# CIN tower with MLP on one core: copies of x in half blocks, whole loads, one more plain group, lookups in two blocks

## The chip, the cores and the metric

The kernel runs on one core of a Trainium2 chip. The metric is the device time of one execution in microseconds. The core has five engines that run their own instruction streams and meet at semaphores: TensorE (PE in the profile), VectorE (DVE), ScalarE (ACT), GpSimd (POOL) and SyncE (SP), which here issues all DMAs but the table lookups.

## What is computed

For 512 samples, 32 fields are looked up in 32 tables (rows of 16 floats). A compressed interaction network of three layers follows, then an MLP of three layers. Cut to what matters:

```python
e = stack([tbl_f[ids[:, f]] for f in range(32)], axis=1)        # (512, 32, 16)
x0 = h = e
for i in range(3):                                              # W0: 128 x 1024; W1, W2: 128 x 2048
    z = (x0[:, :, None, :] * h[:, None, :, :]).reshape(B, F * G, E)
    y = relu(einsum('oc,bce->boe', W[i], z) + b[i][None, :, None])
    x_keep, h = (y[:, :64], y[:, 64:]) if i != 2 else (y, y)
    xs.append(x_keep)
z = sum(concatenate(xs, axis=1), axis=2)                        # (512, 256)
h = maximum(concatenate([z, dense_ctx], axis=1) @ W_top1 + b_top1, 0)
h = maximum(h @ W_top2 + b_top2, 0)
y = h @ W_top3
```

## The kernel before

The 8192 columns (sample times embedding element) are cut into 16 chunks of C = 512 columns, 32 samples each. The three layers of the network are called layer 0, 1 and 2 here; in the code, `layer0` is the first, and the argument `layer` or `l` is 0 for layer 1 and 1 for layer 2. Layers 1 and 2 multiply 32 fields by 64 features: 2048 products, 16 tiles of 128 rows, taken in NG = 8 groups of GT = 2 tiles. A step s does layer 1 of chunk s, layer 0 of chunk s + 1 and layer 2 of chunk s - 1. Steps 0 and 1 are written out, steps 2 to 13 are a loop of three steps per pass, steps 14 to 16 are written out again (`over_steps`).

**Groups.** VectorE makes the products of a group, x_rot times h (`make`, L486). `KINDS` says how a group goes on. Kind P (whole): TensorE multiplies the float32 product by float32 weights, two matmuls (L716, products in `prod`, a ring of three buffers). Kinds S and D (split): ScalarE copies the product rounded to float32r (`high`, L599), the rest is taken by subtraction (`low`), on GpSimd for S (L403) and on VectorE for D (L494), and TensorE does three float32r matmuls per tile, six per group (L726 to L728). Layer 1 has kinds SPSDSSDP, layer 2 SPDSPSDS; `USE` is the order in which TensorE takes the groups. VectorE, ScalarE and GpSimd take them by number. `last_user` tells who used a buffer before, so that its next writer waits for that.

**Layer 0** needs 528 products of pairs of fields: four tiles of x_rot times x_near (L465; x_near is a copy in PSUM of x_still, which holds the 32 fields four times over, made by ScalarE in `bring_near`, L607), and the pairs of shift 16 on 32 rows (L471, matmul L692). ScalarE hands the result on (`hand_on`) as h of layer 1, and stores the kept half (`keep`), whose sums over 16 columns VectorE takes (L501).

**The chunk's data.** GpSimd looks up a chunk in eight indirect DMAs of 128 rows (`look_up`, L393). SP stores the gathered 32 x 512 block three times in a scratch tensor in DRAM (REPS = 3, L299), waits for it (`store_all`), and loads from it x_still (L322) and x_rot: partition block q of 32 gets rows that start at `S0[q] + 2 t` for tile t. That is 32 DMAs of 32 partitions per chunk (`load`, L315). x_rot has three slots, one per chunk in flight. In a loop step GpSimd numbers the rows for chunk s + 2 (L387), does the four S subtractions of layer 1, the eight lookups, and the four S subtractions of layer 2. Part 0 of x_rot (tiles 0 to 5) and part 1 are loaded when VectorE has done its last products with that slot.

At the start SP issues the weights, stores chunk 0 when its lookups have landed, and loads it in pieces. At the end the first MLP layer for 448 samples runs between layer 1 and layer 2 in step 15, the second in step 16, and what the last 64 samples need comes behind layer 2 of chunk 15.

## Time and profile before

| | us |
|---|---|
| median of 3 runs | 551.6 (551.37 to 552.82) |
| the profiled execution | 551.59 |
| its span, first to last instruction | 549.8 |
| TensorE busy | 503.2 (92%) |
| VectorE busy | 440.8 (80%) |
| ScalarE busy | 288.5 (52%) |
| GpSimd busy | 429.1 (78%) |
| mean granted clock of TensorE | 0.966 of 2.4 GHz |

Busy time is the sum of an engine's instructions; it doesn't say which engine the others wait for. A float32 matmul stands in the profile as two passes, each with a weight load (PEld). A matmul's end is modelled, so distances between starts tell more than its duration. The idle time of a row, in brackets, is what the engine waited just before it, with what ended the wait. Lookups are DMA_INDIRECT rows of POOL.

### The profile page before, as it was taken

What the parts mean: (1) busy time and instruction counts of PE and PEld (TensorE: products, weight loads), DVE (VectorE), ACT (ScalarE), POOL (GpSimd) and SP (SyncE); (2) the same over time, 40 slices, a digit from 0 to 9 for tenths busy, and PEclk for the clock granted to TensorE, in tenths of its full rate; (3) what the DMA queues carried; (4) which work ended last, traced back from release to release, by engine and by line L of the source; (5) the groups of instructions that cost most, each with busy time, mean ns of one, the idle gap of its engine ahead of it and who ended that gap; (6) DMA issues with size and microseconds to landing.
All of it is one profiled execution on the core that took longest, in us unless ns stands there. A gap on an engine that the chain in (4) does not pass through costs nothing.

```text
span 549.8 us, 6737 instructions
## 1 busy us (share of the span) xinstructions
PE 503.2 (92%) x1674; PEld 315.3 (57%) x1674; DVE 440.8 (80%) x407; ACT 288.5 (52%) x329; POOL 429.1 (78%) x276
## 2 busy tenths in 40 slices
PE   0486849999999999999999999999999999999997
PEld 0134425666657575757575656566666657574666
DVE  0255457999899979998999999998989898984650
ACT  2033153747484837575665647474747483834531
POOL 6877343889898999989898989898989896752550
PEclk9987787999999999999999999999999999999996
DMA  6579591574939292939585776758493939200000
GB/s 201 126 214 258 139 261 35 130 216 82 251 79 263 55 260 66 261 78 219 124 200 136 170 167 168 175 137 206 109 234 80 255 75 261 92 4 0 1 0 0
DMA packets 55621, 79.54 MB, mean 145 GB/s; under 512 B 11123, under 2 KB 19987, under 8 KB 55478
## 3 DMA queue, kind: packets, MB, share of 16 engines
q1 hardware_dynamic: 51510, 78.31, 56.7%
q0 software_dynamic: 4096, 1.06, 1.8%
q8 instruction: 6, 0.10, 0.1%
q14 instruction: 9, 0.07, 0.0%
HBM read 76.18 MB, written 3.15 MB: 144 GB/s over the span
## 4 chain that ended last, share of the span: by engine, by line
POOL 41%; PE 21%; issue 20%; DMA 9%; SPq 8%; ACT 1%; POOLq 0%; DVE 0%
POOL low_S L403 24%; POOL emb L393 16%; SPq L315 6%; DMA scratch<-emb 5%; DMA emb<-in_tables,rows_sb 3%; PE y L716 2%; PE y L726 2%; PE side L716 2%; PE y L728 2%; PE y L727 2%; PE side L789 2%; SPq L299 2%; PE side L726 1%; PE side L728 1%; PE side L727 1%
## 5 line engine op out<-in xcount | busy, mean ns | idle before, releaser
L403 POOL TENSOR_TENSOR low_S<-rough,high_S 128x1024 fp32r<-128x1024 f32 x128 | 302.7, 2394 | 63.3 <-ACT high_S L599 63.1
L599 ACT ACTIVATE high_S<-rough 128x1024 fp32r<-128x1024 f32 x128 | 134.3, 1056 | 42.6 <-DVE rough L486 39.5
L393 POOL DMA_INDIRECT emb<-in_tables,rows_sb x128 | 123.9, 968 | 37.0 <-issue 36.0
L494 DVE TENSOR_TENSOR low_D<-rough_d,high_D 128x1024 fp32r<-128x1024 f32 x64 | 78.3, 1223 | 29.9 <-ACT high_D L599 29.4
L486 DVE TENSOR_TENSOR rough<-x_rot,side 128x1024 f32<-128x1024 f32 x64 | 77.7, 1213 | 13.6 <-ACT side L568 11.0
L599 ACT ACTIVATE high_D<-rough_d 128x1024 fp32r<-128x1024 f32 x64 | 65.8, 1028 | 32.7 <-PE side L728 23.2
L486 DVE TENSOR_TENSOR rough<-x_rot,h 128x1024 f32<-128x1024 f32 x64 | 77.8, 1215 | 1.7 <-ACT h L568 1.3
L688 PE MATMUL side<-prod,w_sb 128*128 128x512 f32 x128 | 62.0, 629 | 6.8 <-DVE prod L465 6.8
L726 PE MATMUL side<-high_S,w_high 128*128 128x512 f32 x120 | 59.8, 498 | 7.7 <-POOL low_S L403 7.7
L716 PE MATMUL y<-prod,wp_sb 128*128 128x512 f32 x136 | 65.7, 605 | 0.3 <-DVE prod L486 0.3
L568 ACT ACTIVATE kept<-side,cb_sb 64x512 f32<-64x512 f32 x31 | 21.2, 683 | 79.9 <-PE side L728 79.5
L726 PE MATMUL y<-high_S,w_high 128*128 128x512 f32 x136 | 55.7, 410 | 6.8 <-POOL low_S L403 6.8
L716 PE MATMUL side<-prod,wp_sb 128*128 128x512 f32 x120 | 58.0, 607 | 0.0
L727 PE MATMUL y<-low_S,w_high 128*128 128x512 f32 x136 | 53.7, 395 | 0.0
L728 PE MATMUL y<-high_S,w_low 128*128 128x512 f32 x136 | 53.6, 394 | 0.0
L728 PE MATMUL side<-high_S,w_low 128*128 128x512 f32 x120 | 47.5, 396 | 0.0
L727 PE MATMUL side<-low_S,w_high 128*128 128x512 f32 x120 | 47.3, 394 | 0.0
L688 PEld LDWEIGHTS side<-prod,w_sb 128*128 128x128 f32 x128 | 25.5, 202 | 35.2 <-issue 28.6
L726 PE MATMUL y<-high_D,w_high 128*128 128x512 f32 x68 | 40.2, 591 | 3.2 <-DVE low_D L494 3.2
L716 PEld LDWEIGHTS y<-prod,wp_sb 128*128 128x128 f32 x136 | 24.2, 189 | 31.8 <-issue 29.8
L465 DVE TENSOR_TENSOR prod<-x_rot,side 128x1024 f32<-128x1024 f32 x30 | 35.2, 1215 | 7.4 <-ACT side L607 7.4
L486 DVE TENSOR_TENSOR prod<-x_rot,h 128x1024 f32<-128x1024 f32 x32 | 38.8, 1213 | 1.8 <-PE side L716 1.8
(66 smaller groups left out, 683.1 us busy)
## 6 DMA issues: line engine op xcount, KB each, us to landing
x_rot<-scratch SPq DMA_DIRECT2D x508, 128.0 KB, 5.1
x_still<-scratch SPq DMA_DIRECT2D x16, 256.0 KB
scratch<-emb SPq DMA_DIRECT2D x48, 64.0 KB
emb<-in_tables,rows_sb POOLq DMA_INDIRECT x128
x_rot<-in_w_split SPq DMA_DIRECT2D x1, 1536.0 KB, 9.0
x_rot<-in_top SPq DMA_DIRECT2D x2, 512.0 KB
wp_sb<-in_w_plain SPq DMA_DIRECT2D x1, 512.0 KB, 9.7
...
```

What stands on the lines that cost most here:

```text
L315: sp.dma_start(x_rot[F * q:F * q + F, k, t:t + n, :], windows(c, S0[q] + 2 * t, n)).then_inc(done, 16)
L393: nc.gpsimd.indirect_dma_start(out=emb[:, k, j, :], out_offset=None, in_=tables, in_offset=bass.IndirectOffsetOnAxis(ap=rows_sb[:, k, j:j ...
L403: nc.gpsimd.tensor_tensor(low["S"][:, at, :, :], rough[:, slot("rough S", layer, g), :, :], high["S"][:, at, :, :].bitcast(F32), ALU.subtr ...
L465: nc.vector.tensor_tensor(prod[:, slot("P", -1, g), :, :], x_rot[:, k, GT * g:GT * g + GT, :], twice(near), ALU.mult).then_inc(s_made0, 1)
L486: nc.vector.tensor_tensor(dst, x_rot[:, (k - layer) % SLOTS, GT * g:GT * g + GT, :], twice(h[layer][:, :]), ALU.mult).then_inc(s_made[laye ...
L494: nc.vector.tensor_tensor(low["D"][:, at, :, :], rough_d[:, :, :], high["D"][:, at, :, :].bitcast(F32), ALU.subtract).then_inc(s_low["D"][ ...
L599: nc.scalar.activation(high[kind][:, slot(f"parts {kind}", layer, g), :, :], src, ACT.Copy).then_inc(s_high[layer], 1)
L688: mm = nc.tensor.matmul(y[0][:, :], w0_sb[:, GT * g + t, :], prod[:, slot("P", -1, g), t, :], start=g == 0 and t == 0, stop=False)
L716: mm = nc.tensor.matmul(total, wp_sb[:, OF["P"].index((l, g)), t, :], prod[:, slot("P", l, g), t, :], start=start and t == 0, stop=stop an ...
L726: nc.tensor.matmul(total, w_hi, hi, start=start and t == 0, stop=False)
L727: nc.tensor.matmul(total, w_hi, lo, start=False, stop=False)
L728: mm = nc.tensor.matmul(total, w_lo, hi, start=False, stop=stop and t == GT - 1)
```

## The change

Three things are changed, and two follow from them.

1. **Scratch and loads.** A chunk's block is cut into two half blocks of 16 fields. Nine of them stand one under the other in DRAM (BLOCKS = 0 1 1 0 1 0 0 1 0, 144 rows), written by three DMAs, on 128, 64 and 64 partitions, that each repeat their source. Partition p gets rows p, p + 1, ..., p + 15: one contiguous run, so a load of several tiles is one DMA over 128 partitions. x_still is read in four DMAs of 32 rows, at rows 0, 39, 0 and 40. The weights are arranged to match. Layer 0's last product is a fifth tile on all 128 partitions.
2. **Group 7 of layer 2 is whole** (kind P instead of S). TensorE's order of layer 2 becomes 1 2 0 4 3 7 6 5. With seven users of `prod` per step in three buffers, the slot depends on the step.
3. **Lookups** are for chunk s + 3 in every step up to 12, in two blocks of four: behind the subtractions of layer 1 and behind those of layer 2.
4. SP loads chunk c and only then stores chunk c + 1; x_still is loaded between (in the loop) or behind (chunk 2) the two parts of x_rot.
5. The loop over steps is three passes instead of four; steps 11 to 16 are written out.

SP's queue at the start, chunk 0 and the stores of chunk 1. Before (scratch<-emb is a store, x_rot<-scratch a load):

```order
8 L299 DMA scratch<-emb 4x32x128 x2
9 L333 DMA x_still<-scratch 128x1x512
10 L315 DMA x_rot<-scratch 32x2x512 x8
11 L315 DMA x_rot<-scratch 32x512 x4
12 L315 DMA x_rot<-scratch 32x2x512 x4
13 L315 DMA x_rot<-scratch 32x512 x4
14 L299 DMA scratch<-emb 4x32x128 x4
15 L315 DMA x_rot<-scratch 32x2x512 x16
```

After:

```order
7 L296 DMA scratch<-emb 128x3x128
8 L296 DMA scratch<-emb 64x2x128
9 L296 DMA scratch<-emb 64x128
10 L306 DMA x_rot<-scratch 128x1024
11 L302 DMA x_still<-scratch 32x512 x4
12 L306 DMA x_rot<-scratch 128x1536 x2
13 L306 DMA x_rot<-scratch 128x4096
14 L296 DMA scratch<-emb 128x3x128
```

The 36 loads of x_rot of chunk 0, of 32 partitions each, have become 4 of 128 partitions; three stores stand ahead of them instead of two, and x_still is 4 DMAs.

GpSimd in one step of the loop, from the row numbers to those of the next step. Before:

```order
20 L387 TENSOR_TENSOR rows_sb<-ids_sb 128x8
22 L403 TENSOR_TENSOR low_S<-rough,high_S 128x1024
24 L403 TENSOR_TENSOR low_S<-rough,high_S 128x1024
26 L403 TENSOR_TENSOR low_S<-rough,high_S 128x1024
29 L403 TENSOR_TENSOR low_S<-rough,high_S 128x1024
30 L393 DMA emb<-in_tables,rows_sb 128x16 x8
32 L403 TENSOR_TENSOR low_S<-rough,high_S 128x1024
34 L403 TENSOR_TENSOR low_S<-rough,high_S 128x1024
36 L403 TENSOR_TENSOR low_S<-rough,high_S 128x1024
38 L403 TENSOR_TENSOR low_S<-rough,high_S 128x1024
```

After:

```order
24 L376 TENSOR_TENSOR rows_sb<-ids_sb 128x8
26 L392 TENSOR_TENSOR low_S<-rough,high_S 128x1024
28 L392 TENSOR_TENSOR low_S<-rough,high_S 128x1024
30 L392 TENSOR_TENSOR low_S<-rough,high_S 128x1024
33 L392 TENSOR_TENSOR low_S<-rough,high_S 128x1024
34 L382 DMA emb<-in_tables,rows_sb 128x16 x4
36 L392 TENSOR_TENSOR low_S<-rough,high_S 128x1024
38 L392 TENSOR_TENSOR low_S<-rough,high_S 128x1024
40 L392 TENSOR_TENSOR low_S<-rough,high_S 128x1024
41 L382 DMA emb<-in_tables,rows_sb 128x16 x4
```

One subtraction of layer 2 is gone, and four of the eight lookups stand behind layer 2.

The diff, cut to its core:

```diff
-S0 = [0, 8, 1, 9]
 T = F * G // P
 T0 = 4
-TD, QD = 4, 1
-REPS = 3
+
+
+
+HALF = F // 2
+BLOCKS = [0, 1, 1, 0, 1, 0, 0, 1, 0]
+ROWS = HALF * len(BLOCKS)
+FIELD = [HALF * BLOCKS[row // HALF] + row % HALF for row in range(ROWS)]
+assert all({*FIELD[p:p + T], *FIELD[p + G:p + G + T]} == {*range(F)} for p in range(G))
+
+STILL = [0, 39, 0, 40]
...
-KINDS = ["SPSDSSDP", "SPDSPSDS"]
-
-USE = [[1, 0, 3, 2, 4, 7, 5, 6], [1, 2, 0, 3, 4, 6, 5, 7]]
+KINDS = ["SPSDSSDP", "SPDSPSDP"]
+
+USE = [[1, 0, 3, 2, 4, 7, 5, 6], [1, 2, 0, 4, 3, 7, 6, 5]]
...
+STORES = 3
...
-def slot(buf, layer, g):
-
-    return TAKEN[buf[-1]].index((layer, g)) % RING[buf]
-
-
-def last_user(buf, s, edge, layer, g):
-
-    order, ring = TAKEN[buf[-1]], RING[buf]
+def slot(buf, k, layer, g):
+
+    return (len(TAKEN[buf[-1]]) * (k % SLOTS) + TAKEN[buf[-1]].index((layer, g))) % RING[buf]
+
+
+def last_user(buf, s, k, edge, layer, g):
+
+    order = TAKEN[buf[-1]]
     n = order.index((layer, g))
     while True:
-        n -= ring
+        n -= 1
         back, (l, j) = -(n // len(order)), order[n % len(order)]
+        if slot(buf, k - back, l, j) != slot(buf, k, layer, g):
+            continue
         if edge is None or 0 <= edge - back - l < CHUNKS:
             return s - back - l, l, j
...
-            with eng.Fori(0, (STEPS - 5) // SLOTS) as j:
+            with eng.Fori(0, (STEPS - 8) // SLOTS) as j:
                 for s in range(2, 2 + SLOTS):
                     step(j * SLOTS + s, j + s // SLOTS, s % SLOTS, None)
-            for s in range(STEPS - 3, STEPS):
+            for s in range(STEPS - 6, STEPS):
...
-            v = scratch[c, row:row + F, :]
-            return bass.AP(v.tensor, v.offset, [[C, F], [2 * C, tiles], [1, C]])
+            v = scratch[c, row:row + 1, :]
+            return bass.AP(v.tensor, v.offset, [[C, P], [1, tiles * C]])
+
+        def blocks(c, first, apart, times, parts):
+
+            v = scratch[c, HALF * first:HALF * first + 1, :]
+            return bass.AP(v.tensor, v.offset, [[C // Q, parts], [HALF * apart * C, times], [1, C // Q]])
...
+            def store(c, i, k):
 
                 sp.wait_ge(s_gather[k], 16 * JC * (i + 1))
-                store(c, k)
+                rows = emb[:, k, :, :].rearrange("p (a j) e -> p a (j e)", a=1)
+                for part, first, times in ((slice(0, P), 0, 3), (slice(0, G), 5, 2), (slice(G, P), 2, 1)):
+                    n = part.stop - part.start
+                    sp.dma_start(blocks(c, first, 3, times, n),
+                                 rows[part, :, :].to_broadcast([n, times, JC * E])).then_inc(s_store, 16)
+
+            def load_still(c, done):
+
+                for q in range(Q):
+                    sp.dma_start(x_still[F * q:F * q + F, :], scratch[c, STILL[q]:STILL[q] + F, :]).then_inc(done, 16)
+
+            def load(c, k, t0, t1, done):
+
+                sp.dma_start(x_rot[:, k, t0:t1, :].rearrange("p t n -> p (t n)"),
+                             windows(c, t0, t1 - t0)).then_inc(done, 16)
+
+            def fetch(c, k):
 
                 sp.wait_ge(s_store, stored(c))
 
-            def load(c, k, t0, t1, done):
-
-
-                for t in range(t0, t1, GT):
-                    for q in (0, 2, 1, 3):
-                        n = min(GT, t1 - t)
-                        sp.dma_start(x_rot[F * q:F * q + F, k, t:t + n, :],
-                                     windows(c, S0[q] + 2 * t, n)).then_inc(done, 16)
-
-            def fetch(c, i, k, part, prior):
-
-                t0, t1 = ((0, PART), (PART, T))[part]
-                if part == 0:
-                    sp.dma_start(x_still[:, :], still(c)).then_inc(s_x[k][0], 16)
-                if prior:
-
-                    sp.wait_ge(s_made[1], made(c - SLOTS, 1, t1 // GT - 1))
-                load(c, k, t0, t1, s_x[k][part])
-
-
-            sp.wait_ge(s_gather[0], 16 * JC)
-            store(0, 0, range(2))
...
+                sp.wait_ge(s_used[-1], NG0 * c)
+                load_still(c, s_x[k][0])
+                sp.wait_ge(s_made[1], made(c - SLOTS, 1, NG - 1))
+                load(c, k, PART, T, s_x[k][1])
+
+
+            store(0, 0, 0)
 
             sp.wait_ge(s_store, stored(0))
-            sp.dma_start(x_still[:, :], still(0)).then_inc(s_start[0], 16)
             load(0, 0, 0, GT, s_start[0])
+            load_still(0, s_start[0])
             load(0, 0, GT, T0 + 1, s_start[1])
             load(0, 0, T0 + 1, PART_0, s_x[0][0])
-            store(0, 0, range(2, REPS), s_store3)
-
-            sp.wait_ge(s_gather[1], 16 * JC)
-            store(1, 1)
-
-            sp.wait_ge(s_store3, 16)
             load(0, 0, PART_0, T, s_x[0][1])
 
+            store(1, 0, 1)
+
             sp.wait_ge(s_store, stored(1))
+            load(1, 1, 0, PART, s_x[1][0])
 
             sp.wait_ge(s_used[-1], NG0)
-            fetch(1, 0, 1, 0, False)
-            fetch(1, 0, 1, 1, False)
-            store_all(2, 0, 2)
+            load_still(1, s_x[1][0])
+            load(1, 1, PART, T, s_x[1][1])
+            store(2, 0, 2)
+
+            sp.wait_ge(s_store, stored(2))
+            load(2, 2, 0, PART, s_x[2][0])
+
+            sp.wait_ge(s_wlow, 1)
+            load(2, 2, PART, T, s_x[2][1])
+
             sp.wait_ge(s_used[-1], NG0 * 2)
-            fetch(2, 0, 2, 0, False)
-
-            sp.wait_ge(s_wlow, 1)
-            fetch(2, 0, 2, 1, False)
-            with sp.Fori(1, CHUNKS // SLOTS) as i:
+            load_still(2, s_x[2][0])
+            store(3, 1, 0)
+            with sp.Fori(1, (CHUNKS - 1) // SLOTS) as i:
                 for k in range(SLOTS):
 
-                    sp.wait_ge(s_used[-1], NG0 * (i * SLOTS + k))
-                    store_all(i * SLOTS + k, i, k)
-                    fetch(i * SLOTS + k, i, k, 0, True)
-                    fetch(i * SLOTS + k, i, k, 1, True)
-            for c in range(CHUNKS // SLOTS * SLOTS, CHUNKS):
-                sp.wait_ge(s_used[-1], NG0 * c)
-                store_all(c, c // SLOTS, c % SLOTS)
-                fetch(c, c // SLOTS, c % SLOTS, 0, True)
-                fetch(c, c // SLOTS, c % SLOTS, 1, True)
+                    fetch(i * SLOTS + k, k)
+                    store(i * SLOTS + k + 1, i + (k + 1) // SLOTS, (k + 1) % SLOTS)
+            for c in range((CHUNKS - 1) // SLOTS * SLOTS, CHUNKS):
+                fetch(c, c % SLOTS)
+                if c + 1 < CHUNKS:
+                    store(c + 1, (c + 1) // SLOTS, (c + 1) % SLOTS)
...
             def step(s, i, k, edge):
 
-                ahead = 3 if edge == 0 else 2 if edge is None else 0
-                k2 = (k + ahead) % SLOTS
+                c, ahead = s + SLOTS, edge is None or edge + SLOTS < CHUNKS
                 if ahead:
-                    number_rows(s + ahead, k2)
+                    number_rows(c, k)
                 if edge != LAST_STEP:
                     s_groups = [g for l, g in OF["S"] if l == 0]
                     for g in s_groups:
                         if ahead and g == s_groups[-1]:
 
-                            pool.wait_ge(s_rows, s + ahead + 1)
-                        take_low(s, 0, g)
+                            pool.wait_ge(s_rows, c + 1)
+                        take_low(s, k, 0, g)
                 if ahead:
-                    look_up(k2)
+                    look_up(k, range(JC // 2))
                 if edge != 0:
                     for g in [g for l, g in OF["S"] if l == 1]:
-                        take_low(s - 1, 1, g)
+                        take_low(s - 1, k, 1, g)
+                if ahead:
+                    look_up(k, range(JC // 2, JC))
...
-                nc.vector.tensor_tensor(x_still[SHIFT16, :], x_rot[SHIFT16, k, TD, :], near[SHIFT16, :],
-                                        ALU.mult).then_inc(s_made0, 1)
+                nc.vector.tensor_tensor(x_still[:, :], x_rot[:, k, T0, :], near, ALU.mult).then_inc(s_made0, 1)
...
-                nc.tensor.matmul(y[0][:, :], w0d_sb[SHIFT16, :], x_still[SHIFT16, :],
+                nc.tensor.matmul(y[0][:, :], w0_sb[:, T0, :], x_still[:, :],
```

## Rows read from the trace of the kernel before

**Rows 1.** The page, part 1: busy us, share of the span, instructions

```profile
PE 503.2 (92%) x1674; PEld 315.3 (57%) x1674; DVE 440.8 (80%) x407; ACT 288.5 (52%) x329; POOL 429.1 (78%) x276
```

**Rows 2.** Windows: stretch, us, busy PE, PEld, DVE, ACT, POOL; clock, DMA share, GB/s

```profile
230.86:259.76 28.90, 28.38 (x100) 18.23 (x99) 27.10 (x26) 17.34 (x20) 26.59 (x17) 1.00 0.67 156
```

**Rows 3.** Timeline of POOL, one loop step: start, us, instruction, [idle before <-releaser]

```profile
230.86 0.96 POOL L393 DMA_INDIRECT emb<-in_tables,rows_sb  x1 [0.16 <-issue]
232.12 0.94 POOL L393 DMA_INDIRECT emb<-in_tables,rows_sb  x1 [0.31 <-issue]
...
240.57 9.44 POOL L403 TENSOR_TENSOR low_S<-rough,high_S 128x1024 fp32r<-128x1024 f32 x4
...
250.14 9.47 POOL L403 TENSOR_TENSOR low_S<-rough,high_S 128x1024 fp32r<-128x1024 f32 x4
259.76 0.96 POOL L393 DMA_INDIRECT emb<-in_tables,rows_sb  x1 [0.16 <-issue]
```

**Rows 4.** Waits of PE from 144 to 375: us in total, times, longest

```profile
PE y L726 <- POOL low_S L403: 4.4, 8, 0.6
```

**Rows 5.** Timeline of PE: layer 1's ends, and its first groups in steps 14, 15

```profile
92.02 3.59 PE L688 MATMUL side<-prod,w_sb 128*128 128x512 f32 x8
...
235.52 3.59 PE L688 MATMUL side<-prod,w_sb 128*128 128x512 f32 x8
...
455.13 1.88 PE L716 MATMUL side<-prod,wp_sb 128*128 128x512 f32 x4
...
483.20 1.88 PE L716 MATMUL side<-prod,wp_sb 128*128 128x512 f32 x4
...
494.89 0.91 PE L754 MATMUL side<-feat,x_rot 128*128 128x448 f32 x2
```

**Rows 6.** Timeline of PEld: layer 0 with the whole group behind; a whole group

```profile
235.29 0.41 PEld L688 LDWEIGHTS side<-prod,w_sb 128*128 128x128 f32 x2
...
239.04 0.29 PEld L692 LDWEIGHTS side<-x_still,w0d_sb 32*128 32x128 f32 x2 [0.76 <-issue]
240.09 0.30 PEld L716 LDWEIGHTS y<-prod,wp_sb 128*128 128x128 f32 x2 [0.76 <-issue]
...
241.91 0.19 PEld L727 LDWEIGHTS y<-low_D,w_high 128*128 128x128 f32 x1 [0.24 <-issue]
...
252.46 0.41 PEld L716 LDWEIGHTS side<-prod,wp_sb 128*128 128x128 f32 x2
...
254.41 0.19 PEld L727 LDWEIGHTS side<-low_S,w_high 128*128 128x128 f32 x1 [0.24 <-issue]
254.64 0.19 PEld L728 LDWEIGHTS side<-high_S,w_low 128*128 128x128 f32 x1
```

**Rows 7.** Timeline of ACT (first two) and DVE in the same step

```profile
242.57 1.06 ACT L599 ACTIVATE high_S<-rough 128x1024 fp32r<-128x1024 f32 x1 [0.27 <-DVE rough L486]
...
257.45 1.03 ACT L599 ACTIVATE high_D<-rough_d 128x1024 fp32r<-128x1024 f32 x1 [1.98 <-PE side L728]
...
258.51 1.22 DVE L494 TENSOR_TENSOR low_D<-rough_d,high_D 128x1024 fp32r<-128x1024 f32 x1 [1.68 <-ACT high_D L599]
```

**Rows 8.** Timeline of SP's queue at the start

```profile
14.48 1.31 SPq L299 DMA_DIRECT2D scratch<-emb  x2
18.40 0.61 SPq L333 DMA_DIRECT2D x_still<-scratch  x1
19.05 9.48 SPq L315 DMA_DIRECT2D x_rot<-scratch  x20
```

**Rows 9.** Windows: weights loading (first two; rows of 2 and 12 KB), x loading

```profile
3.00:4.00 1.00, 0.00 (x0) 0.00 (x0) 0.00 (x0) 0.00 (x0) 0.72 (x2) 1.00 0.91 330
...
7.00:8.00 1.00, 0.00 (x0) 0.00 (x0) 0.00 (x0) 0.00 (x0) 0.81 (x1) 1.00 0.92 381
...
68.00:80.00 12.00, 6.95 (x25) 4.15 (x23) 5.87 (x6) 5.02 (x7) 4.54 (x2) 0.96 1.04 254
```

**Rows 10.** Timeline of ACT: x_near of chunk 2

```profile
76.99 0.60 ACT L607 ACTIVATE side<-x_still 128x512 f32<-128x512 f32 x1 [5.90 <-DMA x_rot<-scratch]
```

More of the change, by code:

```diff
@@ L74 @@
 assert all(sorted(order) == list(range(NG)) for order in USE)
-assert all(len(TAKEN[buf[-1]]) % n == 0 for buf, n in RING.items())
 EARLY = 3
 SLOTS = 3
+STORES = 3
 STEPS = CHUNKS + 1
 LAST_STEP = STEPS - 1
-assert (STEPS - 5) % SLOTS == 0
+assert (STEPS - 8) % SLOTS == 0
 PART = 6
 PART_0 = 8
-assert max(S0) + 2 * (PART_0 - 1) + F <= 2 * F
 LOTS = [(0, (CHUNKS - 2) * BC), ((CHUNKS - 2) * BC, B)]
@@ L477, in make @@
                 buf = {"P": "P", "S": "rough S", "D": "rough D"}[kind]
-                dst = {"P": prod, "S": rough}[kind][:, slot(buf, layer, g), :, :] if kind != "D" else rough_d[:, :, :]
-                last = last_user(buf, s, edge, layer, g)
+                dst = {"P": prod, "S": rough}[kind][:, slot(buf, k, layer, g), :, :] if kind != "D" else rough_d[:, :, :]
+                last = last_user(buf, s, k, edge, layer, g)
                 if last and kind == "P":
@@ L679, in _, with layer0 @@
         def _(pe):
-            def layer0(c, first):
+            def layer0(c, k, first):
                 if not first:
@@ L691, in layer0, with layer @@
                 pe.wait_ge(s_made0, NG0 * (c + 1))
[L692 removed]
+                nc.tensor.matmul(y[0][:, :], w0_sb[:, T0, :], x_still[:, :],
                                  start=False, stop=True).then_inc(s_used[-1], 1)
[L695 removed]
+            def layer(s, k, l, edge, between=None, at_group=None):
                 c = s - l
@@ L817, in step @@
                 if edge != 0:
-                    layer(s, 1, edge, lambda: mlp3(0), NG // 2 if edge == LAST_STEP else None)
+                    layer(s, k, 1, edge, lambda: mlp3(0), NG // 2 if edge == LAST_STEP else None)
             L0_WITHIN = 5
-            pe.wait_ge(s_w0ready, 3)
+            pe.wait_ge(s_w0ready, 1)
             pe.wait_ge(s_wp, 16)
-            pe.wait_ge(s_store, 16 * 2)
+            pe.wait_ge(s_store, stored(0))
             keep_warm(WARM_BEFORE, y[1])
-            layer0(0, True)
+            layer0(0, 0, True)
             keep_warm(WARM_BETWEEN, y[1])
@@ L844 @@
     p = np.arange(P)
-    shift = np.array(S0)[p // F][:, None] + 2 * np.arange(T)[None, :]
-    f12 = (shift + (p % F)[:, None]) % F
+    field = np.array(FIELD)
+    f12 = field[p[:, None] + np.arange(T)[None, :]]
     pair12 = f12 * G + (p % G)[:, None]
-    r0 = (p % F)[:, None] + 0 * f12[:, :T0]
-    w0 = a["L0_rec_W0"].T
+    r0 = field[np.array(STILL)[p // F] + p % F][:, None] + 0 * f12[:, :T0 + 1]
+    f0 = f12[:, :T0 + 1]
+    lower, upper = np.minimum(r0, f0), np.maximum(r0, f0)
+    pairs, first = np.unique(lower * F + upper, return_index=True)
+    assert len(pairs) == F * (F + 1) // 2
+    none = np.full(r0.size, F * F)
+    at_a, at_b = none.copy(), none.copy()
+    at_a[first] = pairs
+    at_b[first] = np.where((lower == upper).ravel()[first], F * F, (upper * F + lower).ravel()[first])
+    w0 = np.concatenate([a["L0_rec_W0"].T, np.zeros((1, O), np.float32)])
     w1 = np.roll(a["L0_rec_W1"], G, axis=0).T
```

108 lines of the change are left out of this document (43 added, 65 removed).

## The prediction

> **What bounds the kernel now.** I read the page's busy shares first, then a loop step in the windows, then the two engines that fill it, then the start. TensorE is busy 92% of the span, GpSimd 78% [rows 1]. In a loop step, though, both are full: of 28.90 us TensorE works 28.38 and GpSimd 26.59 [rows 2], and GpSimd's missing 2.3 us are the gaps of 0.3 us between its eight lookups (one is shown at 232.12 [rows 3]). Its sequence closes on itself [rows 3]: lookups from 230.86 to 240.57 (9.71 us), four subtractions of layer 2 (9.44), the row numbers (0.13 to the next start), four of layer 1 (9.47), and the next lookup at 259.76. So GpSimd sets the loop step at 28.9 us, and TensorE waits for it once per step, 8 times and 4.4 us in eight steps [rows 4]. TensorE alone needs less: in a step without lookups the first groups of layer 1 stand 28.07 us apart (455.13 and 483.20 [rows 5]). The wait costs more than its 0.55 us because the pipeline refills behind it. So GpSimd's relief is worth at most 28.9 - 28.07 = 0.83 us per step; TensorE is right behind.
>
> I call E(s) the end of layer 1 of chunk s on TensorE. E(1) is 92.02, and E(15) 494.89, where the first MLP matmul starts [rows 5]; between them lie 402.87 us in 14 steps, 12 of them at 28.9. Before E(1) something else rules: ScalarE copies x_still of chunk 2 to x_near only at 76.99, after 5.90 us of waiting for x_rot [rows 10], and E(1) is 15.03 us behind that. The loads of the first three chunks set the start.
>
> **Part 1, TensorE.** A group kept whole takes four passes: first weight load 252.46, second load of the next split group 254.41, less one split pass of 0.23: 1.72 us. A split group is six passes of 0.23, 1.38 us [rows 6]. One group of layer 2 made whole **costs TensorE 0.34 us per step**; it is no relief here. The matmul of x_still on 32 rows becomes one on 128. Before, layer 0 and the whole group behind it, 14 passes, run from 235.29 to 241.91, 6.62 us; at the whole group's rate (0.43 a pass) they would take 14 x 0.43 + 0.23 = 6.25. The rows show why: the weight loads at 239.04 and 240.09 come after 0.76 us idle, others after 0.24 [rows 6]. I take 0.37 us back. Bounds: 0 and 0.37. TensorE's own step stays at 28.07 + 0.34 - 0.37 = 28.04 us.
> The Trainium skill, "TensorE: Matmul & The Clock Gate", Why this matters for your kernels, has a single K=32 matmul take the same time as one of K=128; "TensorEngine Tiling (Array Packing)", Key Properties, has a change of tiling mode drain the array. By the first alone the 0.37 us would not come back and the sum would end 2.5 us later (an estimate); the gaps at 239.04 speak for the second.
>
> **Part 2, GpSimd.** A subtraction less takes 2.36 us from its step: 28.9 - 2.36 = 26.5. It is no longer full, but lookups still stand in a queue ahead of subtractions that TensorE wants, so I follow the tightest of them. With E = 235.52 [rows 5], ScalarE ends the copy of layer 2's group 5 at 242.57 + 1.06 = E + 8.1 [rows 7]. Its subtraction ends at E + 10.5, the four lookups behind it (half of 9.71) at E + 15.35, the row numbers at 15.5, and three subtractions of layer 1 (groups 0, 2, 4) at E + 22.6. TensorE, unhindered, wants group 4 at E + 28.04 - 5.85 = E + 22.2 (behind it come three split groups and a whole one). GpSimd is thus late by about 0.45. VectorE's phase hangs on group 3 of layer 1 (ScalarE at 257.45 waits for TensorE, VectorE at 258.51 for ScalarE [rows 7]), which TensorE takes before that wait; so what is lost in one step brings the next copy forward relative to E, and the lateness settles at half, 0.25. **A step with lookups: 28.3 us.** Bounds: 28.04 (TensorE alone) and 28.9 (no gain). All eight lookups in one place would keep the hole at 9.7 us; the halves fit the two pauses.
> Lookups run three chunks ahead instead of two, so steps 1 to 12 have them. After: 12 x 28.3 + 2 x 28.04 = 395.7 against 402.87: **-7.2 us** (-10.3 to 0).
>
> **Part 3, the loads.** A load of a chunk was 32 DMAs of 128 KB on 32 partitions; each holds SP for about 0.47 us (9.48 for 20 [rows 8]), 15 us together. Now it is two of 1.5 and 2.5 MB on 128 partitions. The stores go from 3 x 64 KB to 288 KB in three DMAs, x_still from one DMA to four. In the loop this lies idle: DMA moves 156 GB/s there [rows 2], and TensorE waited for nothing that came of it [rows 4]. At the start it decides. Chunks 0 to 2 need 3 x (4.19 + 0.26) = 13.37 MB before x_near of chunk 2, because the queue now puts x_still of chunk 2 behind both loads. The chain: the stores of chunk 0 had landed at 18.40 [rows 8]; a third one is issued, about 0.6 more: 19.0. First bytes 1.3 later (an estimate: under half of the 3.2 us that the second store took from its issue, near 15.2, to 18.40). Between two chunks the store has to land (3.2, of it 0.7 queued behind the load before) and the load to start (1.3): 3.8 us, twice. At the end 1.0 for landing. In all 19.0 + 1.3 + 7.6 + 1.0 = 28.9 us plus 13.37 MB at rate R.
> R is not in the trace. The same source on 32 partitions gives 254 GB/s with the queues full; weights on 128 partitions give 330 in rows of 2 KB and 381 in rows of 12 KB, from another source [rows 9]. I take 340, near the 128-partition rows: x_near at 28.9 + 39.3 = 68.2 instead of 76.99, **-8.8 us**. Bounds: 381 (-13.0) and 254 (+4.5). The 15.03 us behind it I keep; GpSimd's extra lookups of step 1 fall into pauses in which it waits for ScalarE. Chunk 1's loads come earlier by the same reasoning, so they are not the later ones.
> The Trainium skill, "SBUF — State Buffer", Door 1: The DMA port swizzle, says that 32 partitions reach 8 of 16 ports and 128 all of them, with 189 and 328 GB/s measured at 1 MiB. By 328 the landing would be 69.7 and the sum 1.5 us worse (an estimate); the 254 here are above its 189, probably since neighbouring DMAs go to different quarters, which no row shows.
>
> **At nothing.** The weights' sum on VectorE is one operation instead of three, and TensorE's first work waits for the stores at 18.40 anyway. x_still's product has 128 partitions at the same 512 columns. The ring of three product buffers has seven users per step; the tightest reuse is layer 2's group 1, written 2.2 us after TensorE is through with layer 1's group 7, as before. VectorE has the same number of operations, 27.1 us of 28.3 [rows 2]: it is next, 1.2 us away. ScalarE loses a copy. Three more steps written out cost a branch less each. If the 1.2 us of cover on VectorE were gone, the step would be its 27.1 plus what it waits for ScalarE.
>
> **The end.** Layer 2 of chunks 14 and 15 lies behind E(15), TensorE bound: 2 x 0.34 = **+0.7 us**.
>
> **Sum.** Span 549.8 - 8.8 - 7.2 + 0.7 = 534.5. The profiled execution took 551.59, 1.8 more than its span, and stands at the median of 551.6. So 536.3 us.
>
> **The rivals.**
> 1. *The loads stay at the old rate* (R 254, because the overlapping rows of a 288 KB source limit it, not the partitions). x_near at 81.5, +4.5: 551.6 + 4.5 - 7.2 + 0.7 = 549.6. For it: the 254 come with the DMA engines' share at full [rows 9]. Against: the 330 with 2 KB rows.
> 2. *GpSimd stays the bound* (the copy of group 5 or the lookups come later than in my chain; the step stays 28.9). 551.6 - 8.8 + 0.7 = 543.5. For it: only 0.4 us of room. Against: 2.36 us less in its queue.
> 3. *Both better*: R 381 and the step at 28.04: 551.6 - 13.0 - 10.3 + 0.7 = 529.0. Against: the chain of part 2.
> 4. *Slower*: the long rows of the large loads, 2 KB apart in the source, hit the same memory from all 16 engines and fall below the old rate; x_still waits behind them. It decides from the point at which the start loses 6.5 us: 13.37 MB in 54.6 us, R = 245 GB/s. At a tenth below that, 220, it is 551.6 + 12.7 - 7.2 + 0.7 = 557.8. For it: nothing was loaded in this form from this source. Against: all rows on 128 partitions.
>
> **How the numbers follow.** Forecast (R 300 to 381, step 28.1 to 28.5; 529 to 542) 0.55; rival 1 0.18; rival 2 0.12; rival 3 0.08; rival 4 0.07. The likeliest gives 536.3. For eight in ten I take in the forecast, rival 3, rival 2 and the nearer part of rival 1: 528 to 547. A measurement here tells 0.3%, 1.7 us, from no change. Faster by more: the forecast, rivals 2 and 3 and nearly all of rival 1, 0.90. Within: 0.04, slower 0.06.
>
> **What would show it.** Part 1: E(14) to E(15) at 28.0, weight loads of x_still's matmul with gaps of 0.24. Part 2: loop step 28.3, TensorE waiting 0.2 to 0.3 us for the subtraction of layer 1's group 4, GpSimd idle about 1.5 us. Part 3: over 300 GB/s in the first 60 us, x_near of chunk 2 near 68, E(1) near 83. Wrong if the step is 28.9, if VectorE waits for product buffers, or if the start's DMA rate is under 260.

## The result and the profile after

The changed kernel takes 544.83 us (median of 4 runs, 544.53 to 547.35) against 552.07 (551.37 to 552.82) for the kernel before on the same chip: ratio 0.9879, 95% interval 0.9846 to 0.9912. That is 7.2 us gained where 15.3 were forecast; the time lies inside the range of 528 to 547, but the likeliest case did not come. The profiled execution took 544.72 us, its span is 542.9.

The page of the kernel after, part 1 (answers to [rows 1]), and the line of the DMA rate in 40 slices of 13.6 us:

```profile
PE 499.2 (92%) x1642; PEld 311.4 (57%) x1642; DVE 438.5 (81%) x405; ACT 271.5 (50%) x313; POOL 392.5 (72%) x260
...
GB/s 212 246 281 317 245 67 268 40 311 29 211 145 186 171 151 204 78 255 69 286 31 319 27 185 169 159 197 138 219 62 272 50 301 1 84 1 0 1 0 0
```

GpSimd is indeed relieved, 392.5 us busy instead of 429.1, and TensorE has the same 92%. The shares say nothing of where the missing 8 us are. The ends of layer 1 on TensorE do. Timeline of PE, kernel after (start, us, instruction; the first matmul of layer 0 follows E(s) directly):

```profile
77.61 3.59 PE L674 MATMUL side<-prod,w_sb 128*128 128x512 f32 x8
...
105.92 3.59 PE L674 MATMUL side<-prod,w_sb 128*128 128x512 f32 x8
...
136.80 3.60 PE L674 MATMUL side<-prod,w_sb 128*128 128x512 f32 x8
...
165.11 3.59 PE L674 MATMUL side<-prod,w_sb 128*128 128x512 f32 x8
...
193.43 3.59 PE L674 MATMUL side<-prod,w_sb 128*128 128x512 f32 x8
...
430.66 3.59 PE L674 MATMUL side<-prod,w_sb 128*128 128x512 f32 x8
...
458.69 3.59 PE L674 MATMUL side<-prod,w_sb 128*128 128x512 f32 x8
...
490.45 0.91 PE L740 MATMUL side<-feat,x_rot 128*128 128x448 f32 x2
```

From 77.61 the steps are 28.31, **30.88**, 28.31, 28.32, then 31.84, 28.47, 28.32, 31.80, 28.51, 28.30, 31.74, 28.25, 28.03, 31.76, to E(15) = 490.45, where the first MLP matmul starts. Two in three are the 28.3 of the forecast; every third is 2.6 to 3.7 us too long. Five of them make 16.7 us. The sum of the forecast, beside the trace:

| term | forecast | measured (before to after) |
|---|---|---|
| start, E(1) | -8.8 | 92.02 to 77.61: -14.4 |
| loop, E(1) to E(15) | -7.2 | 402.87 to 412.84: +10.0 |
| end, behind E(15) | +0.7 | 54.91 to 52.45: -2.5 |
| span | -15.3 | 549.8 to 542.9: -6.9 |

Who waits in a long step? The step from 105.92, at the change from layer 2 to layer 1, one engine after another: ACT, POOL, DVE and PE timelines of the kernel after (in brackets the idle time ahead and what ended it).

```profile
122.54 2.00 ACT L585 ACTIVATE high_S<-rough 128x1024 fp32r<-128x1024 f32 x2 [6.47 <-PE y L714]
```

```profile
123.67 4.72 POOL L392 TENSOR_TENSOR low_S<-rough,high_S 128x1024 fp32r<-128x1024 f32 x2 [2.57 <-ACT high_S L585]
```

```profile
125.48 1.22 DVE L480 TENSOR_TENSOR low_D<-rough_d,high_D 128x1024 fp32r<-128x1024 f32 x1 [3.70 <-ACT high_D L585]
```

```profile
122.03 0.39 PE L714 MATMUL y<-high_S,w_low 128*128 128x512 f32 x1
122.26 1.88 PE L702 MATMUL side<-prod,wp_sb 128*128 128x512 f32 x4
126.08 0.50 PE L712 MATMUL side<-high_S,w_high 128*128 128x512 f32 x1 [1.94 <-POOL low_S L392]
```

ScalarE stands idle for 6.47 us, until TensorE's matmul at 122.03, the very last of layer 2, has ended (122.42). Only then may it write high_S for the first S group of layer 1. Behind it wait, in this order, GpSimd 2.57 us, VectorE 3.70, and TensorE, which has only a whole group (its products, at 122.26) to do in the meantime. The waits of the kernel after from 144 to 375 us show it twice more; the first row also holds GpSimd's ordinary waits for ScalarE (us in total, times, longest):

```profile
POOL low_S L392 <- ACT high_S L585: 22.0, 18, 2.6
...
ACT high_S L585 <- PE y L714: 12.9, 2, 6.5
```

The four later long steps cost about 0.9 us more than the first, though TensorE's wait in them is no longer (1.86 to 1.94 us; the second ends at 213.59). Behind it TensorE's clock fell: seven of its next passes stand 0.43 us apart instead of 0.23, and the granted clock (third column from the right) is

```profile
212.00:216.00 4.00, 2.41 (x7) 1.88 (x7) 3.00 (x3) 3.11 (x5) 4.00 (x3) 0.75 0.26 74
```

where it is 1.00 from 126 to 130, behind the first of these waits. Five steps at the first one's 2.6 us would make 12.9 of the 16.7; the other 3.9 us go with the lower clock. Why it fell four times and not the first stays open.

The reading that suggested itself: the ring of high_S and low_S ("parts S") has four slots. Before, a step had 8 S groups, twice the ring. Now it has 7, and slots are counted 7 x k + position, modulo 4, with k running 0, 1, 2, 0. Inside the three chunks the count goes on without a break; from k = 2 back to k = 0 it jumps from 20 (slot 0) to 0 (slot 0). Layer 1's first S group then gets the slot of layer 2's last, which in the new order (`USE` ends in 6, 5) is TensorE's last work of that layer. The other cause in question was the two blocks of lookups, which also sit at this place in GpSimd's queue (the lookups end at 120.86, before it idles).

### The profile page after: what moved, and what is told of

It is laid out like the page before. It is cut to its first block, busy times and chain, and to the rows that moved or that the text cites. A ratio compares the mean times of both kernels' runs of the same rounds, so it can differ in the third digit from the quotient of the medians.

```text
span 542.9 us, 5557 instructions
## 1 busy us (share of the span) xinstructions
PE 499.2 (92%) x1642; PEld 311.4 (57%) x1642; DVE 438.5 (81%) x405; ACT 271.5 (50%) x313; POOL 392.5 (72%) x260
## 4 chain that ended last, share of the span: by engine, by line
PE 39%; POOL 35%; issue 20%; DMA 2%; ACT 1%; DVE 0%; POOLq 0%; SPq 0%; ACTq 0%
POOL low_S L392 19%; POOL emb L382 16%; PE y L702 7%; PE side L674 4%; PE side L712 4%; PE y L712 3%; PE side L702 3%; PE side L714 3%; PE side L713 3%; PE y L714 3%; PE y L713 3%; DMA x_still<-scratch 2%; PE side L775 1%; PE side L678 1%; ACT high_S L585 1%
## 5 line engine op out<-in xcount | busy, mean ns | idle before, releaser
L392 POOL TENSOR_TENSOR low_S<-rough,high_S 128x1024 fp32r<-128x1024 f32 x112 | 264.7, 2385 | 95.3 <-ACT high_S L585 94.9
L585 ACT ACTIVATE high_S<-rough 128x1024 fp32r<-128x1024 f32 x112 | 117.9, 1057 | 73.0 <-DVE rough L472 37.3
L702 PE MATMUL y<-prod,wp_sb 128*128 128x512 f32 x200 | 94.1, 593 | 0.5 <-DVE prod L472 0.5
L712 PE MATMUL side<-high_S,w_high 128*128 128x512 f32 x120 | 59.6, 497 | 16.7 <-POOL low_S L392 16.5
L472 DVE TENSOR_TENSOR prod<-x_rot,h 128x1024 f32<-128x1024 f32 x48 | 58.1, 1211 | 1.6 <-PE side L702 1.6
L702 PEld LDWEIGHTS y<-prod,wp_sb 128*128 128x128 f32 x200 | 37.6, 189 | 36.1 <-issue 33.5
L472 DVE TENSOR_TENSOR rough<-x_rot,h 128x1024 f32<-128x1024 f32 x48 | 58.1, 1211 | 0.1
L712 PE MATMUL y<-high_S,w_high 128*128 128x512 f32 x104 | 47.8, 460 | 4.1 <-POOL low_S L392 4.1
L712 PEld LDWEIGHTS side<-high_S,w_high 128*128 128x128 f32 x120 | 23.2, 193 | 35.5 <-POOL low_S L392 28.0
L714 PE MATMUL y<-high_S,w_low 128*128 128x512 f32 x104 | 41.3, 397 | 0.0
L713 PE MATMUL y<-low_S,w_high 128*128 128x512 f32 x104 | 40.9, 393 | 0.0
```

What stands on the lines that cost most here:

```text
L392: nc.gpsimd.tensor_tensor(low["S"][:, at, :, :], rough[:, slot("rough S", k, layer, g), :, :], high["S"][:, at, :, :].bitcast(F32), ALU.su ...
L472: nc.vector.tensor_tensor(dst, x_rot[:, (k - layer) % SLOTS, GT * g:GT * g + GT, :], twice(h[layer][:, :]), ALU.mult).then_inc(s_made[laye ...
L585: nc.scalar.activation(high[kind][:, slot(f"parts {kind}", k, layer, g), :, :], src, ACT.Copy).then_inc(s_high[layer], 1)
L702: mm = nc.tensor.matmul(total, wp_sb[:, OF["P"].index((l, g)), t, :], prod[:, slot("P", k, l, g), t, :], start=start and t == 0, stop=stop ...
L712: nc.tensor.matmul(total, w_hi, hi, start=start and t == 0, stop=False)
L713: nc.tensor.matmul(total, w_hi, lo, start=False, stop=False)
```

## The experiments

The kernel before was measured again beside the runs: its median was 547.7 us beside runs 1 to 4, 547.6 beside 5, 7, 8 and 10, and 548.2 beside 6, 9 and 11, against 552.07 beside the changed kernel. So each ratio is taken to the kernel before of its own measurement, and stretches of the profiled executions are compared between runs. The start has a scatter of its own: runs 3 and 4 have the same code up to E(1), and E(1) is 80.41 in one and 77.70 in the other. A difference of 2 to 3 us in E(1) is therefore not put down to an edit here.

**1. Both S rings repaired.** The slots of three chunks written out by hand, so that the same slot never returns in under three turns, also over the seam (slot 0 does return after three in places, with two others between; the expectation below says three others).

```diff
+TURN = [0, 1, 2, 3, 0, 1, 2, 0, 3, 1, 2, 0, 3, 1, 0, 2, 3, 1, 0, 2, 3]
+FIXED = ['rough S', 'parts S']
...
-    return (len(TAKEN[buf[-1]]) * (k % SLOTS) + TAKEN[buf[-1]].index((layer, g))) % RING[buf]
+    n = len(TAKEN[buf[-1]]) * (k % SLOTS) + TAKEN[buf[-1]].index((layer, g))
+    return TURN[n] if buf in FIXED else n % RING[buf]
```

> The changed kernel with a table of slots for the S buffers (rough and parts) in which no slot is taken again before three others were, also where the third step hands over to the first. Theory A (the seam: 7 uses a step in 4 slots give 21 in three steps, so the first S group of every third step gets the very slot that layer 2's last S group holds, and ScalarE's copy waits for the end of layer 2 on TensorE, 6.5 us): every loop step is 28.3 us, the five steps of 30.9 to 31.8 are gone, 17 us less, about 528 us. Theory B (every third step is long for another reason: the loads, the row numbers or the product ring): still 31.8 every third step, 545 us.

Measured 528.81 us, ratio 0.9687 (0.9619 to 0.9755), span 525.9. Timeline of PE, this kernel, over the step that was 30.88:

```profile
106.25 3.60 PE L677 MATMUL side<-prod,w_sb 128*128 128x512 f32 x8
...
134.50 3.60 PE L677 MATMUL side<-prod,w_sb 128*128 128x512 f32 x8
```

It is 28.25 now, and no step is above 28.32. E(1) to E(15) is 77.93 to 473.45, 395.52 us: the 395.7 of the forecast. The granted clock is 1.00 over all of it. The seam cost the change 412.84 - 395.52 = 17.3 us in the loop, the lower clock included. The spans differ by 17.0, the medians by 16.0; by the ratios it is only 1.9%, some 10 us, because the kernel before was 4 us slower beside the changed kernel.

**2. Only the parts' ring repaired** (FIXED without 'rough S').

> As e1, but only the slots of the parts (ScalarE's copies and the subtracted rest) follow the table; the rough products of VectorE keep the seam. Theory A: the cost sits in the parts alone, since TensorE frees them, while a rough slot is free once GpSimd has subtracted, 10.5 us behind the end of layer 1, where VectorE arrives at 10.4; within 2 us of e1. Theory A2 (the rough products share the cost): between e1 and the changed kernel, 533 to 540 us.

530.18 us, ratio 0.9684 (0.9618 to 0.975), span 528.2. The difference in span to run 1 is E(1), 80.25 instead of 77.93, within the scatter of the start; E(1) to E(15) takes 395.50 us as in run 1. So the cost is in the slots of high_S and low_S, which TensorE holds until it has multiplied them; rough S, which GpSimd frees earlier, had the same seam and cost nothing.

**3. Group 7 split again** (8 S groups, no seam), the rest of the change kept.

```diff
-KINDS = ["SPSDSSDP", "SPDSPSDP"]
+KINDS = ["SPSDSSDP", "SPDSPSDS"]
-USE = [[1, 0, 3, 2, 4, 7, 5, 6], [1, 2, 0, 4, 3, 7, 6, 5]]
+USE = [[1, 0, 3, 2, 4, 7, 5, 6], [1, 2, 0, 3, 4, 6, 5, 7]]
```

> The changed kernel with group 7 of layer 2 split again (kinds and TensorE's order of before), so 8 S groups a step in 4 slots and no seam; lookups in two blocks and the new loads stay. My sum: GpSimd is full again, 28.9 us a step as before, start 14 us earlier: about 537 us. If the whole group was no gain at all, equal to e1.

559.74 us, ratio 1.0207 (1.0148 to 1.0267), span 558.2: slower than the kernel before. Steps with lookups are 30.6 us (three of them 31.6 to 31.7), those without 27.7. Its waits, PE, from 144 to 375:

```profile
PE side L712 <- POOL low_S L392: 17.1, 14, 2.3
```

Timeline of POOL, this kernel, layer 2's subtractions between the two blocks of lookups:

```profile
235.99 0.94 POOL L382 DMA_INDIRECT emb<-in_tables,rows_sb  x1 [0.30 <-issue]
237.80 4.70 POOL L392 TENSOR_TENSOR low_S<-rough,high_S 128x1024 fp32r<-128x1024 f32 x2 [0.86 <-ACT high_S L585]
243.52 4.74 POOL L392 TENSOR_TENSOR low_S<-rough,high_S 128x1024 fp32r<-128x1024 f32 x2 [1.02 <-ACT high_S L585]
248.40 0.96 POOL L382 DMA_INDIRECT emb<-in_tables,rows_sb  x1
```

GpSimd's 26.6 us of work, six gaps of 0.3 between lookups, 0.3 at the starts of the two blocks, and the two pauses here in which it waits for ScalarE, 1.9: that is 30.6. My expected 28.9 left these pauses out; the second block starts only behind them.

**4. Run 3 with a seam made on purpose:** one is added to the S count of every third chunk.

> e3 with a seam made on purpose: the slots of every third step are turned by one, so that the first S group of the next step gets the slot of layer 2's last. In this order that last S group is also TensorE's last. Theory A: one step in three is 3 us or more longer than in e3, 15 us or more over the run. Theory B: as e3.

559.48 us, ratio 1.0226 (1.0168 to 1.0284), steps with lookups 30.6 as in run 3: there the expected cost did not come. The seam was there, in the waits of ACT from 144 to 375:

```profile
ACT high_S L586 <- PE y L715: 17.8, 5, 5.0
```

ScalarE waits up to 5.0 us and the step is no longer for it. GpSimd, behind it, waits for ScalarE 1.0 us at the longest, where it was 2.6 in the changed kernel: its queue is late anyway. The run has one seam at which GpSimd has slack, from step 14 to step 15, without lookups. There the wait is paid. Timelines of ACT and PE, this kernel:

```profile
490.85 2.01 ACT L586 ACTIVATE high_S<-rough 128x1024 fp32r<-128x1024 f32 x2 [4.53 <-PE y L715]
```

```profile
474.70 3.59 PE L675 MATMUL side<-prod,w_sb 128*128 128x512 f32 x8
...
494.40 0.50 PE L713 MATMUL side<-high_S,w_high 128*128 128x512 f32 x1 [1.87 <-POOL low_S L393]
...
505.13 0.91 PE L741 MATMUL side<-feat,x_rot 128*128 128x448 f32 x2
```

That step is 30.43 us, against 27.66 in run 3. So the seam costs 2.8 us where GpSimd has slack, and nothing where it has none.

**5. Run 1 with all eight lookups in one block** behind layer 1's subtractions, as before the change.

```diff
-                    look_up(k, range(JC // 2))
+                    look_up(k, range(JC))
...
-                if ahead:
-                    look_up(k, range(JC // 2, JC))
```

> e1 (no seam) with all eight lookups of a step in one block behind layer 1's subtractions, as before the change. If the two blocks matter (my chain): GpSimd is at the lookups until 6.4 us behind the end of layer 1, ends the first subtraction of layer 2 at 8.8 where TensorE wants it at 7.4, so a step is 28.8 to 29.4 us instead of 28.3 and the run 6 to 13 us longer than e1. If the subtraction that is gone is all that matters: as e1.

526.3 us, ratio 0.9605 (0.9549 to 0.9661), span 525.4, steps 28.07. I had expected it longer, and it is 0.24 us a step shorter. Run 1's waits of PEld (weight loads) from 144 to 375 have

```profile
PEld side L715 <- POOL low_S L395: 5.1, 16, 0.4
```

and run 5 has none of layer 1, only

```profile
PEld y L713 <- POOL low_S L395: 1.5, 8, 0.2
```

which is no longer than the gap of 0.24 that a weight load has there without a wait [rows 6]. So the second block, behind layer 2's subtractions, is what made layer 1's subtractions late, by the 0.25 us or so of the forecast. E(1) to E(15) takes 392.94 us, 2.6 less than in run 1. E(1) is 80.04 against 77.93, so the span is only 0.5 shorter; that lies within the scatter of the start and is not shown to come from the one block (in run 11, also with one block, E(1) is no later than in run 10).

**6. Group 7 split again and one block**, the counterpart of run 5.

> Group 7 split as before, all lookups in one block behind layer 1 as before; new of the change are only the loads, x_still on 128 partitions and lookups three chunks ahead. Theory: the 30.6 us step of the run with the group split and two blocks comes from the two blocks in a GpSimd that has no slack (a lookup block ahead of the subtractions of layer 1 that TensorE waits for); with one block the step is 28.9 again, span about 80 + 402 + 52 = 534 to 537. Rival: it comes from something else that the two have in common (loads, lookups three ahead); then the step stays near 30.6 and the span near 557.

533.42 us, ratio 0.974 (0.9686 to 0.9795), span 531.5; steps 28.9, and the wait of the kernel before [rows 4] is back:

```profile
PE y L710 <- POOL low_S L392: 5.6, 8, 0.7
```

With one block the group kept whole is thus worth 0.83 us a step (28.9 to 28.07), with two blocks 2.3 (30.6 to 28.3).

**7. Run 1 with x_still's matmul on 32 partitions.**

```diff
-                nc.tensor.matmul(y[0][:, :], w0_sb[:, T0, :], x_still[:, :],
+                nc.tensor.matmul(y[0][:, :], w0_sb[F:2 * F, T0, :], x_still[F:2 * F, :],
```

> e1 with the matmul of x_still's product on 32 partitions again (the other 96 rows of pairs are left out of the sum). If the change of the array's rows costs 0.37 us as I took from the trace: steps without lookups 28.40 instead of 28.03, steps with lookups 28.45 to 28.65 instead of 28.31, the run 3 to 5 us longer. If a 32-row matmul costs what a 128-row one does: no step changes.

532.4 us, ratio 0.9721 (0.9659 to 0.9783), span 531.1 against 525.9. This kernel leaves out the pairs that stand on the other 96 partitions. Steps without lookups are 28.45 us instead of 28.03, those with lookups 28.47 instead of 28.3, and E(1) to E(15) takes 3.0 us more; the other 2.2 us of the span are at E(1), within its scatter. Timeline of PEld, this kernel, then run 1 at the same matmul:

```profile
453.68 0.29 PEld L681 LDWEIGHTS side<-x_still,w_sb 32*128 32x128 f32 x2 [0.76 <-issue]
454.73 0.30 PEld L705 LDWEIGHTS y<-prod,wp_sb 128*128 128x128 f32 x2 [0.76 <-issue]
```

```profile
420.39 0.19 PEld L681 LDWEIGHTS side<-x_still,w_sb 128*128 128x128 f32 x1 [0.24 <-issue]
420.82 0.19 PEld L681 LDWEIGHTS side<-x_still,w_sb 128*128 128x128 f32 x1 [0.24 <-issue]
```

A matmul on 32 partitions among full ones costs 0.42 us by the step, on its way in and on its way out. The Trainium skill, "TensorE: Matmul & The Clock Gate", Why this matters for your kernels, has a single K=32 matmul take the same time as one of K=128; between full ones here the step pays the 0.42. The Trainium skill, "TensorEngine Tiling (Array Packing)", Key Properties, has the change of mode drain the array, and the two gaps of 0.76 agree with that.

**8. Run 1 with each load cut into four of 32 partitions**, rows of 12 and 20 KB as in the change.

```diff
-                sp.dma_start(x_rot[:, k, t0:t1, :].rearrange("p t n -> p (t n)"),
-                             windows(c, t0, t1 - t0)).then_inc(done, 16)
+                v = scratch[c, t0:t0 + 1, :]
+                for q in (0, 2, 1, 3):
+                    sp.dma_start(x_rot[F * q:F * q + F, k, t0:t1, :].rearrange("p t n -> p (t n)"),
+                                 bass.AP(v.tensor, v.offset + F * q * C, [[C, F], [1, (t1 - t0) * C]])).then_inc(done, 16)
```

> e1 with each load of x_rot in four DMAs of 32 partitions (rows stay 12 and 20 KB long). If the partitions set the rate: back to 250 to 290 GB/s when the queues are full, x_near of chunk 2 at 72 to 78 us, the run 8 to 14 us longer than e1. If the length of the rows sets it: as e1.

551.66 us, ratio 1.0072 (1.0044 to 1.01), span 553.8. Its ScalarE waits for x_still of chunk 2 until 87.42:

```profile
87.42 0.60 ACT L598 ACTIVATE side<-x_still 128x512 f32<-128x512 f32 x1 [20.09 <-DMA x_still<-scratch]
```

and E(1) is 102.2, 24.3 us later than in run 1. I had expected 8 to 14 us; the direction was right, the size was not. The 27.9 us of span are these 24.3 and, in this profiled execution, 3.6 in the last matmuls (below); the medians are 22.9 us apart. TensorE waited longer and its granted clock fell with that, 0.72 from 48 us to E(1) against 0.89 in run 1; what share of the 24.3 this is stays open. In the loop the steps are 28.3 as in run 1, though the DMA engines are now busy 77% of the loop instead of 47%.

**9. Run 1 with each load cut along its rows**, 128 partitions, rows of 4 KB (one DMA for each pair of tiles).

> Repaired rings, each load cut by tile pairs: 128 partitions as in the change, rows of 4 KB instead of 12 and 20. With the run on 32 partitions at 12 and 20 KB (213 GB/s from 18 to 62 us, E(1) 102.2) this tells the partitions from the row length. Theory: the partitions set the rate; 18 to 62 us stays over 300 GB/s and E(1) within 2 us of 77.9, steps 28.3, span 525 to 528. Rival: the row length has a share of its own, as with the weights (330 at 2 KB, 381 at 12 KB); the rate falls by 5 to 10 per cent, E(1) comes at 80 to 82, span 528 to 531.

528.57 us, ratio 0.969 (0.9607 to 0.9773), span 524.7, E(1) 76.77. Windows from 24 to 28 us and from 18 to 62, of runs 1, 8 and 9 in this order; the last two columns are the DMA engines' busy share and GB/s:

```profile
24.00:28.00 4.00, 2.69 (x6) 1.08 (x7) 1.92 (x2) 0.00 (x0) 3.40 (x4) 1.00 1.08 424
...
18.00:62.00 44.00, 36.64 (x94) 18.96 (x95) 25.41 (x23) 13.31 (x15) 37.38 (x31) 0.96 0.87 320
```

```profile
24.00:28.00 4.00, 1.98 (x4) 0.68 (x4) 1.07 (x2) 0.00 (x0) 3.10 (x5) 1.00 1.01 258
18.00:62.00 44.00, 30.16 (x70) 14.04 (x71) 18.09 (x17) 10.18 (x12) 31.73 (x30) 0.92 0.92 213
```

```profile
24.00:28.00 4.00, 3.81 (x9) 1.54 (x10) 1.92 (x2) 0.00 (x0) 3.41 (x4) 1.00 1.02 396
18.00:62.00 44.00, 36.30 (x92) 18.91 (x92) 24.92 (x23) 13.31 (x15) 36.76 (x32) 0.92 0.91 320
```

With the queues full (share about 1) 32 partitions give 258 GB/s, as before the change (254 [rows 9]), and 128 give 424, or 396 in rows of 4 KB. Runs 8 and 9 cut a chunk's loads into eight DMAs each, so the number of DMAs isn't it either. The partitions of a DMA set this rate; the row length is worth little, and over the start nothing.

**10. Run 1 with x_still of chunk 2 issued between its two loads** instead of behind both, and **11. this with the one block of run 5.**

```diff
+            sp.wait_ge(s_used[-1], NG0 * 2)
+            load_still(2, s_x[2][0])
             sp.wait_ge(s_wlow, 1)
             load(2, 2, PART, T, s_x[2][1])
-
-            sp.wait_ge(s_used[-1], NG0 * 2)
-            load_still(2, s_x[2][0])
```

> e1 with x_still of chunk 2 loaded between the two parts of x_rot instead of behind both. If the start is bound by that place in the queue: x_near of chunk 2 near 59 instead of 63.4 us and the run 3 to 4 us shorter. If VectorE and ScalarE are not ready before 63: no change.

> The two edits that helped alone, together: repaired S rings, all eight lookups behind layer 1, and x_still of chunk 2 loaded between its two x_rot loads. If they act on different stretches (one on the loop step, one on the start), they add: alone they moved the span by -0.5 and -4.4 us from 525.9, so span 521.0, ratio about 0.952, steps 28.1. Rival: the block of eight lookups delays the start more when x_near comes earlier (E(1) was 80.0 with it instead of 77.9); then E(1) stays near 76 and the span is 523 to 524.

Run 10: 522.35 us, ratio 0.9538 (0.9485 to 0.9591), span 521.5. E(1) is 73.42, 4.5 us earlier; steps as in run 1. The small DMA had queued behind 2.5 MB that nobody needed yet. x_near of chunk 2 is copied at 61.30 instead of 63.97, and ScalarE no longer waits for the load. That is 2.7 of the 4.5 us. The rest comes behind it, where TensorE stood idle at a lower clock in run 1. Windows of run 1, then of run 10:

```profile
62.00:72.00 10.00, 4.10 (x15) 3.01 (x14) 4.99 (x6) 6.09 (x8) 4.32 (x2) 0.76 0.15 40
```

```profile
62.00:72.00 10.00, 7.64 (x29) 5.29 (x29) 9.07 (x10) 5.41 (x7) 7.22 (x5) 1.00 0.36 133
```

Run 11: 522.1 us, ratio 0.9519 (0.9461 to 0.9576), span 521.6. The steps are 28.07, but the first one, from E(1) = 73.12, takes 29.41 us instead of 28.50, because TensorE waits 1.07 us in it for a subtraction behind the eight lookups. E(15) is 467.46, 1.6 us before run 10's 469.07, so the two edits do add in part. The spans are equal because the last matmuls took 1.7 us longer in this execution, 11.60 us at a granted clock of 0.77. The intervals of the two runs overlap: either is the best version here, by the medians 22 to 23 us faster than the changed kernel and by the ratios 19 to 20.

## Why the prediction was wrong, point by point

- **The step that failed is "At nothing".** It checked the reuse of the ring of three product buffers and of no other. The change takes an S group from a step, and with it the divisibility that the rings of four lived on; the diff even removes the assertion of it and gives `slot` the chunk number. The step's price was 0; runs 1 and 2 put it at 17 us, a wait of 1.9 us on TensorE in every third step, with what the engines need to catch up and, in four of five, a lower clock behind it. The loop came out +10.0 instead of -7.2, which is 17.1 off. That the time still fell inside the range is luck: the start came out 5.6 us and the end 3.2 us better than forecast.
- **Part 2, steps with lookups at 28.3:** right in every step without a seam (28.31, 28.32), and as a whole in run 1 (395.52 against 395.7). Also the wait it was made of is there, at layer 1's group 4 as said. Timeline of PEld, run 1:

```profile
213.40 0.19 PEld L715 LDWEIGHTS side<-high_S,w_high 128*128 128x128 f32 x1 [0.35 <-POOL low_S L395]
```

 Wrong was one sentence of it, "All eight lookups in one place would keep the hole at 9.7 us": in run 5 one block is shorter. The hole of 9.7 us behind layer 1 lies beside layer 0 on TensorE and hardly delays anything; I never followed that order in the chain as I did the other.
- **Rival 2** (the step stays 28.9) is dead in runs 1 and 5; run 6 shows where it lives, with the eighth S group.
- **Part 1:** the step without lookups is 28.03 (430.66 to 458.69), forecast 28.04. The sign named for it, E(14) to E(15), is 31.76 in the changed kernel, since that step has a seam; in run 1 it is 28.03. Giving back 0.37 for x_still's matmul was right; run 7 has 0.42.
- **Part 3:** right in mechanism, mis-sized. x_near of chunk 2 is copied at 63.43, not at 68.2, and E(1) comes 14.2 us behind it, not 15.03; the scatter of E(1), 2.7 us between runs 3 and 4, is in these figures. The first load is issued at 17.80, not at 19.0, which is 1.2 us of it. If the gaps between the chunks are kept as forecast, the rest asks for 13.37 MB in 35.7 us, R = 374 GB/s instead of 340 (an estimate from these times). At the peak, over 4 us with full queues, it is 424 to 443. The kernel after, ACT, and the window in which its loads of chunk 0 run:

```profile
63.43 0.60 ACT L593 ACTIVATE side<-x_still 128x512 f32<-128x512 f32 x1 [4.17 <-DMA x_still<-scratch]
```

```profile
24.00:28.00 4.00, 3.23 (x9) 1.20 (x8) 1.92 (x2) 0.00 (x0) 3.40 (x4) 1.00 1.07 443
```

 Rival 1 (the overlapping source limits the rate) and rival 4 are out: the source is the same in run 8, and only the partitions differ. The fastest weights row, 381 [rows 9], was taken for an upper bound and was none. The Trainium skill, "SBUF — State Buffer", Door 1: The DMA port swizzle, gives 189 and 328 GB/s at 1 MiB for 32 and 128 partitions: the direction agrees. The 258 and 424 here, of 4 us with full queues, are above both; from 18 to 62 us, gaps included, it is 213 and 320.
- **The end:** the two whole groups cost 42.54 - 41.75 = 0.79 us, forecast 0.7. Behind them the trace is 3.25 us shorter, which the forecast had not, for another reason. Windows of the last stretch, kernel before, then after (third column from the right: granted clock):

```profile
536.64:549.80 13.16, 10.36 (x47) 8.31 (x45) 1.18 (x3) 1.39 (x3) 0.00 (x0) 0.62 0.00 0
```

```profile
532.99:542.90 9.91, 7.14 (x47) 5.69 (x45) 1.18 (x3) 1.38 (x3) 0.00 (x0) 0.94 0.00 0
```

 The same 47 matmuls ran mostly at 1.2 GHz before and at 2.4 after. The changed code there is not what makes it: run 8, whose last stretch is the changed kernel's own code, has the same 47 matmuls in 13.51 us at a clock of 0.60, and run 11 in 11.60 at 0.77. What decides it stays open; all of the last stretch is short matmuls with waits between them. The kernel before shows how much it can be worth: its 27 later executions took 544.6 to 551.2 us, at mean granted clocks from 0.981 to 0.966, and the profiled one, with 551.59 us at 0.966, is slower than all of them. So the 1.7 us that the prediction took a measurement to tell was too little: the medians of the kernel before alone lie between 547.6 and 552.1.
